# Pairwise angles of an attention block on another formula, with other buffers and another order of the streams

## The edit

The angle comes from another identity: arccos(c) = pi/2 - 2 arctan(c / (1 + sqrt(1 - c^2))), where the factor 1 / (1 + sqrt(1 - c^2)) is sigmoid(-0.5 log(1 - c^2)). GpSimd squares the cosines of each head into a new buffer; ScalarE takes the log of 1 - c^2 and then the sigmoid on two heads at once; GpSimd (even heads) or VectorE (odd heads) multiplies the cosine by it; arctan, log and exp are as before. The two logs, the difference and the tanh are gone. The new buffer holds four heads where the old one for log(1 - cos) held two; the transposed q/k parts of sequence 1 share the storage of the expert weights in return. The streams of the second and the third block have a new order on every engine, and arctan, log and exp are a stream of their own (w). All orders are replaced; of them only a part is shown.

```diff
@@ -154,32 +154,28 @@
...
     "third": {
...
-        "act": ("x3 a2 x1 a1 x1 a5 x2 a4 x1 a3 x1 a1 x1 a2 x1 a3 x2 a2 x3 a1 x1 a1 x2 a3 x1 a6 x1 a27 x1 "
-               "a2 x1 a1 x1 a6 x1 a2 x1 a6 x1 a2 x1 a8 x1 a8 x8 "),
-        "pool": ("a11 x3 a1 x1 a20 "),
...
+        "act": ("x3 a1 x1 a1 x1 a1 x1 w1 a1 w1 x1 w1 x1 w1 a1 w2 x2 a3 x1 w2 x1 w1 x3 w1 x2 w1 x2 w1 a2 x1 a2 w2 x1 "
+               "w1 a1 w3 a3 w6 a4 w5 a1 x2 w1 a3 x1 w1 x1 w3 a1 x2 w1 x1 w1 a3 x1 w6 a4 w6 x8 "),
+        "pool": ("a22 x1 a1 x1 a1 x2 a40 "),
...
@@ -260,17 +256,18 @@
 
     groups = 2 * NG
     make = [("t_make", h, t) for h in range(groups * HG) for t in range(J)]
-    angles, out, loads = [], [], []
+    angles, weights, out = [], [], []
     for g in range(groups):
         h = g * HG
-        angles += [("t_log", h + hh) for hh in range(HG)] + [("t_diff", h + hh) for hh in range(HG)]
-        angles += [(x, g, hf) for x in ("t_tanh", "t_atan", "t_log1", "t_weigh") for hf in range(2)]
+        angles += [("t_square", h + hh) for hh in range(HG)] + [(x, g, hf) for x in ("t_log", "t_part") for hf in range(2)]
+        angles += [("t_ratio", h + hh) for hh in range(HG)]
+        weights += [(x, g, hf) for x in ("t_atan", "t_log1", "t_weigh") for hf in range(2)]
         out += [("t_sum", g, 0), ("t_sum", g, 1), ("t_keys", g, 0), ("t_sum", g, 2), ("t_sum", g, 3), ("t_keys", g, 1),
                 ("t_values", g), ("t_o_turn", g), ("t_o_norm", g)]
     rest = moe_steps() + [("stack", 1)] + ffn_steps(0) + qkv_steps() + [("stack", 2), ("stack", 3)]
     for seq in range(2):
         rest += [("t_bias", seq), ("t_out", seq), ("t_out_add", seq)] + ffn_steps(1 + seq)
-    return {"m": make, "a": angles, "o": out, "x": rest}
+    return {"m": make, "a": angles, "w": weights, "o": out, "x": rest}
 
 
 def program(nc, io):
@@ -311,8 +308,10 @@
         b_qkv = sb("b_qkv", [3 * D])
         b_out = sb("b_out", [D])
 
-        w_1 = sb("w_1", [2, KD, DFF])
-        w_2 = sb("w_2", [2, FE, D])
+        w_12 = sb("w_12", [2 * KD * DFF + 2 * FE * D])
+        w_1 = w_12[:, 0:2 * KD * DFF].rearrange("p (a k f) -> p a k f", a=2, k=KD)
+        w_2 = w_12[:, 2 * KD * DFF:].rearrange("p (a f d) -> p a f d", a=2, f=FE)
+        qk_part_1 = w_12[:].bitcast(BF16)[:, 0:PARTS * 2 * KD * T].rearrange("p (n c t) -> p n c t", n=PARTS, t=T)
         h_in = sb("h_in", [J, D])
         x_res = sb("x_res", [NB, J, D])
         mt = sb("mt", [KD, T])
@@ -415,9 +414,9 @@
         spilled = sem("spilled"); stack_loaded = sem("stack_loaded")
         s_mm = sem("s_mm"); cos_ready = sem("cos_ready")
         t_dve = sem("t_dve"); o_dve = sem("o_dve")
-        logm_done = sem("logm_done"); logp_done = sem("logp_done")
-        diff_pool = sem("diff_pool"); diff_dve = sem("diff_dve")
-        tanh_done = sem("tanh_done"); atan_done = sem("atan_done"); log1_done = sem("log1_done"); s_ready = sem("s_ready")
+        cos_squared = sem("cos_squared"); sin_logged = sem("sin_logged"); part_ready = sem("part_ready")
+        ratio_pool = sem("ratio_pool"); ratio_dve = sem("ratio_dve")
+        atan_done = sem("atan_done"); log1_done = sem("log1_done"); s_ready = sem("s_ready")
         v_ready = sem("v_ready")
         pv_mm = sem("pv_mm"); ot_ready = sem("ot_ready"); ot_turned = sem("ot_turned"); o_norm = sem("o_norm")
         o_turned = sem("o_turned"); o_ready = sem("o_ready"); wo_mm = sem("wo_mm"); x3_ready = sem("x3_ready")
@@ -462,8 +461,8 @@
         p_decay = decay[:].rearrange("p a (b n) t -> p (a b) n t", n=2)
         dx_t = h1[:, 0].rearrange("p f t -> p (f t)").rearrange("p (j c) -> p j c", j=J)
         diag = h1[:, 1].rearrange("p f t -> p (f t)").rearrange("p (m j n t) -> p m j n t", m=2, j=J, n=2)
-        c_sb = w_1[:].rearrange("p a k f -> p (a k f)").rearrange("p (m n t) -> p m n t", m=2, n=2)
-        b_t = w_2[:].rearrange("p a f d -> p (a f d)")[:, 0:J * NS].rearrange("p (j n) -> p j n", n=NS)
+        c_sb = w_12[:, 0:2 * KD * DFF].rearrange("p (m n t) -> p m n t", m=2, n=2)
+        b_t = w_12[:, 2 * KD * DFF:2 * KD * DFF + J * NS].rearrange("p (j n) -> p j n", n=NS)
 
         def u_bank(i):
             return pb[:, 2 * (i % 2):2 * (i % 2) + 2]
@@ -880,11 +879,11 @@
                         dve.tensor_scalar(att["score"][:, g % 2, h % HG, t], pa[:, i % 2], -1.0 + 1e-7,
                                           1.0 - 1e-7, ALU.max, ALU.min).then_inc(cos_ready, 1)
 
-                    def t_diff(h):
+                    def t_ratio(h):
                         if h % 2:
                             s = att["score"][:, h // HG % 2, h % HG]
-                            dve.wait_ge(logp_done, h + 1)
-                            dve.tensor_tensor(s, s, att["log_m"][:, h % 2], ALU.subtract).then_inc(diff_dve, 1)
+                            dve.wait_ge(part_ready, h // 2 + 1)
+                            dve.tensor_tensor(s, s, att["aux"][:, h % HG], ALU.mult).then_inc(ratio_dve, 1)
 
                     def t_sum(g, hh):
 
@@ -953,7 +952,7 @@
                         scan=scan, weigh=weigh, y_gate=y_gate, hand=hand, logits=logits, rank=rank, route_turn=route_turn,
                         seed=seed, up=up, mix=mix, ffn_stats=ffn_stats, ffn_norm=ffn_norm, ffn_take=ffn_take,
                         ffn_gate=ffn_gate, ffn_up=ffn_up, ffn_down=ffn_down, t_stats=t_stats_, t_ln=t_ln, t_take=t_take, t_qkv=t_qkv, t_squares=t_squares, t_sizes=t_sizes,
-                        t_norm=t_norm, t_turn=t_turn, t_make=t_make, t_diff=t_diff, t_sum=t_sum, t_keys=t_keys, t_o_turn=t_o_turn, t_o_norm=t_o_norm,
+                        t_norm=t_norm, t_turn=t_turn, t_make=t_make, t_ratio=t_ratio, t_sum=t_sum, t_keys=t_keys, t_o_turn=t_o_turn, t_o_norm=t_o_norm,
                         t_bias=t_bias, t_out=t_out, t_out_add=t_out_add)
 
 
@@ -1120,29 +1119,25 @@
                         act.activation(ss[:], ss[:], ACT.Exp, scale=-0.5, bias=norm_bias[:, 0:1]).then_inc(rn_ready, 1)
 
 
-                    def t_log(h):
-                        tables.use(LN_EXP)
-                        s = att["score"][:, h // HG % 2, h % HG]
-                        act.wait_ge(cos_ready, J * (h + 1))
-                        if h >= 2:
-
-                            act.wait_ge(diff_dve if h % 2 else diff_pool, h // 2)
-                        act.activation(att["log_m"][:, h % 2], s, ACT.Ln, scale=-1.0, bias=1.0).then_inc(logm_done, 1)
-                        act.wait_ge(logm_done, h + 1)
-                        act.activation(s, s, ACT.Ln, bias=1.0).then_inc(logp_done, 1)
-
                     def pair(g, hf):
                         return att["score"][:, g % 2, 2 * hf:2 * hf + 2]
 
-                    def t_tanh(g, hf):
-                        tables.use(ATAN, SILU)
-                        act.wait_ge(diff_pool, 2 * g + hf + 1)
-                        act.wait_ge(diff_dve, 2 * g + hf + 1)
-                        act.activation(pair(g, hf), pair(g, hf), ACT.Tanh, scale=0.25).then_inc(tanh_done, 1)
+                    def t_log(g, hf):
+                        tables.use(LN_EXP)
+                        x = att["aux"][:, 2 * hf:2 * hf + 2]
+                        act.wait_ge(cos_squared, g * HG + 2 * hf + 2)
+                        act.activation(x, x, ACT.Ln, scale=-1.0, bias=1.0).then_inc(sin_logged, 1)
+
+                    def t_part(g, hf):
+                        tables.use(ATAN)
+                        x = att["aux"][:, 2 * hf:2 * hf + 2]
+                        act.wait_ge(sin_logged, 2 * g + hf + 1)
+                        act.activation(x, x, ACT.Sigmoid, scale=-0.5).then_inc(part_ready, 1)
 
                     def t_atan(g, hf):
                         tables.use(ATAN)
-                        act.wait_ge(tanh_done, 2 * g + hf + 1)
+                        act.wait_ge(ratio_pool, 2 * g + hf + 1)
+                        act.wait_ge(ratio_dve, 2 * g + hf + 1)
                         act.activation(pair(g, hf), pair(g, hf), ACT.Arctan).then_inc(atan_done, 1)
 
                     def t_log1(g, hf):
@@ -1158,7 +1153,7 @@
                     run("act", name, streams, x_rstd=x_rstd, h_rstd=h_rstd, h_norm=h_norm, logits=logits, in_x=in_x,
                         gate_silu=gate_silu, conv_silu=conv_silu, x_proj=x_proj, dt_proj=dt_proj, decay=decay_, dx_turn=dx_turn, diag=diag_,
                         p_decay=p_decay_, c_rows=c_rows, silu=silu, ffn_rstd=ffn_rstd, ffn_gate=ffn_gate, ffn_silu=ffn_silu, t_rstd=t_rstd_,
-                        t_sizes=t_sizes, t_log=t_log, t_tanh=t_tanh, t_atan=t_atan, t_log1=t_log1, t_weigh=t_weigh)
+                        t_sizes=t_sizes, t_log=t_log, t_part=t_part, t_atan=t_atan, t_log1=t_log1, t_weigh=t_weigh)
 
 
                 @block.gpsimd
@@ -1205,13 +1200,21 @@
                             pool.wait_ge(sq_summed, i - 1)
                         pool.tensor_tensor(w.sq[:, j % 2], w.qk[:, j], w.qk[:, j], ALU.mult).then_inc(squared, 1)
 
-                    def t_diff(h):
+                    def t_square(h):
```

(21 more changed lines are left out.)

## What the kernel has to compute

```python
def _l2norm(t):
    n = jnp.sqrt(jnp.sum(t * t, axis=-1, keepdims=True))
    return t / jnp.maximum(n, 1e-12)
qkv = x @ w_qkv.T + b_qkv
q, k, v = jnp.split(qkv, 3, axis=-1)
q = _l2norm(to_heads(q))
k = _l2norm(to_heads(k))
v = to_heads(v)
cos = jnp.einsum('bhsd,bhtd->bhst', q, k)
g_dist = jnp.arccos(jnp.clip(cos, -1.0 + EPS, 1.0 - EPS)) * SPHERE_RADIUS
attn_score = (1.0 + g_dist / BANDWIDTH ** 0.5) ** (-D_INTRINSIC - ALPHA)
n_r = jnp.sum(attn_score, axis=-1)
n_c = jnp.sum(attn_score, axis=-2)
k_tilde = (n_r ** (-A))[..., :, None] * attn_score * (n_c ** (-A))[..., None, :]
probs = k_tilde / jnp.maximum(jnp.sum(k_tilde, axis=-1, keepdims=True), 1e-12)
out = jnp.einsum('bhst,bhtd->bhsd', probs, v)
```

## Baseline

| | before |
|---|---|
| time, median of 3 (us) | 1021.37 (1020.7 to 1065.53) |
| profiled execution, time (us) | not listed apart from the three above |
| profiled execution, span of the slowest core (us) | 980.8 (cores: 975.0 to 980.8) |
| TensorE busy (us) | 703.7 (72%) |
| VectorE busy (us) | 687.5 (70%) |
| ScalarE busy (us) | 618.5 (63%) |
| GpSimd busy (us) | 239.5 (24%) |
| ScalarE table loads | 57, 73.1 us |
| granted TensorE clock, mean of the core | 0.841 |

### Profiler output for the unedited kernel

The page is one execution under the profiler, slowest core; times in us unless marked ns, Lnnn a source line. Parts: engine busy times, 40 slices in busy tenths (PEclk is TensorE's granted clock), DMA queues, the critical chain, the costliest instruction groups (busy, mean ns, idle before and its releaser), DMA issues.

```text
span 980.8 us, 6996 instructions; the slowest of 8 cores (975.0 to 980.8 us)
## 1 busy us (share of the span) xinstructions
PE 703.7 (72%) x2396; PEld 405.7 (41%) x2396; DVE 687.5 (70%) x921; ACT 618.5 (63%) x512; POOL 239.5 (24%) x98
## 2 busy tenths in 40 slices
PE   4778887699999796434999989972437063625877
PEld 2356654446666553232566664531103021202635
DVE  4579996689999999645555747869585747545532
ACT  1787650278644450003689987689999999999010
POOL 0247773023534343201100301113030303030000
PEclk9889998799999897765899999985657586757879
DMA  8100000302221000084122190001700700000000
GB/s 263 22 1 1 0 1 0 87 0 67 84 64 44 1 0 1 0 139 97 43 65 86 44 108 0 1 1 70 80 0 1 86 0 0 1 0 1 21 1 21
DMA packets 18291, 36.82 MB, mean 38 GB/s; under 512 B 2104, under 2 KB 12864, under 8 KB 17872
## 3 DMA queue, kind: packets, MB, share of 16 engines
q1 hardware_dynamic: 18256, 36.38, 17.3%
HBM read 32.17 MB, written 4.19 MB: 37 GB/s over the span
## 4 chain that ended last, share of the span: by engine, by line
PE 26%; ACT 12%; DVE 8%; issue 4%; DMA 2%; POOL 1%; SPq 1%; DVEq 0%; ACTq 0%
PE pb L1382 5%; PE pb L1394 4%; PE pb L1410 4%; PE pb L1427 3%; PE pb L1420 3%; PE pb L1479 2%; ACT score L1151 2%; ACT score L1146 2%; ACT log_m L1130 2%; ACT score L1141 2%; DMA k_stack<-qk_parts 2%; DVE score L880 1%; POOL score L1212 1%; PE pa L1468 1%; ACT score L1156 1%
## 5 line engine op out<-in xcount | busy, mean ns | idle before, releaser
L1212 POOL TENSOR_TENSOR score<-score,log_m 128x2048 f32<-128x2048 f32 x16 | 72.5, 4529 | 366.4 <-ACT score L1132 366.4
L98 ACT ACT_TABLE_LOAD x57 | 73.1, 1283 | 74.1 <-PEq L430 72.5
L1382 PE MATMUL pb<-mt,w 128*128 128x512 f32 x256 | 119.1, 609 | 0.0
L1394 PE MATMUL pb<-w,h 128*128 128x256 f32 x512 | 115.3, 379 | 0.1
L880 DVE TENSOR_SCALAR score<-pa 128x512 f32<-128x512 f32 x128 | 83.6, 684 | 44.1 <-PE pa L1468 33.7
L1394 PEld LDWEIGHTS pb<-w,h 128*128 128x128 f32 x512 | 97.2, 190 | 20.9 <-issue 7.0
L1468 PE MATMUL pa<-q_stack,k_stack 128*128 128x512 bf16 x128 | 54.9, 461 | 70.3 <-DVE score L880 29.9
L1479 PE MATMUL pb<-score,v_n 128*32 128x512 f32 x256 | 41.9, 814 | 81.1 <-DVE v_n L907 81.1
L1130 ACT ACTIVATE log_m<-score 128x2048 f32<-128x2048 f32 x32 | 60.9, 1903 | 21.3 <-DVE score L880 15.8
L1279 PE MATMUL pb<-h 128*128 128x256 f32 x256 | 63.5, 397 | 14.1 <-DVE state L645 9.8
L1382 PEld LDWEIGHTS pb<-mt,w 128*128 128x128 f32 x256 | 49.7, 195 | 55.4 <-issue 52.1
(11 more groups left out here) (192 smaller groups left out, 1353.0 us busy)
## 6 DMA issues: line engine op xcount, KB each, us to landing
w<-in_w SPq DMA_DIRECT2D x32, 512.0 KB, 3.9
q_stack<-qk_parts SPq DMA_DIRECT2D x32, 128.0 KB, 8.7
k_stack<-qk_parts SPq DMA_DIRECT2D x32, 128.0 KB, 9.3
qk_parts<-w_in_xa SPq DMA_DIRECT2D x1, 1536.0 KB, 5.2
qk_parts<-qk_part SPq DMA_DIRECT2D x1, 1536.0 KB, 5.4
w_in_xa<-in_x SPq DMA_DIRECT2D x2, 512.0 KB, 3.6
w_in_xa<-in_w_in SPq DMA_DIRECT2D x1, 1024.0 KB, 7.8
out<-x_res SPq DMA_DIRECT2D x2, 512.0 KB, 3.0
```

Source lines behind the costliest of these rows:

```text
L98: self.act.preload_act_table_set(name)
L1212: pool.tensor_tensor(s, s, att["log_m"][:, h % 2], ALU.subtract).then_inc(diff_pool, 1)
L1382: last = pe.matmul(bank, w_1[:, e % 2, k, f * P:(f + 1) * P], mt[:, k], start=k == 0, stop=k == KD - 1)
L1394: last = pe.matmul(pd[:, j // 2, (j % 2) * D:(j % 2 + 1) * D], h1[:, e % 2, f, j * P:(j + 1) * P], w_2[:, e % 2, f, :], start=f == 0, stop ...
```

## A guess before measuring

ScalarE was taken to bound the third block from 716 us on. Five groups at 6.6 us give 33 us, an earlier start of group three 5 us: 1021.4 - 38 = 983 us, range 967 to 1003.

## On the chip

The edit cost 2.5% of the run time.

| | before | after |
|---|---|---|
| time, median (us) | 1022.88 (1020.7 to 1065.53, 4 runs, with the 3 of above) | 1048.47 (1046.8 to 1048.69, 4 runs) |
| profiled execution, time (us) | not listed | 1048.65 |
| profiled execution, span (us) | 980.8 | 1046.9 (cores: 1036.9 to 1046.9) |
| TensorE busy (us), mean clock of the core | 703.7, 0.841 | 750.8, 0.796 |
| VectorE busy (us) | 687.5 | 738.3 |

The ratio of after to before is 1.0254, 95% interval 1.0231 to 1.0276: slower by 2.5%. Some executions of every kernel here run at a lower clock on one die or both and take some per cent longer (the 1065.53 us above is one); ratios leave them out. ScalarE has the 55 us less that the change takes from it, and the kernel is 26 us slower.

What follows compares the result with a forecast made beforehand.

Steps and rivals of the forecast that it cites:

- ScalarE's own saving: Third block, groups three to seven: ScalarE drops one log and swaps tanh for sigmoid, 6.6 us less per group, 33 us.
- The stall for the product: Between sigmoid and arctan: GpSimd needs 4.5 us a head against ScalarE's 3.6 us other work, twice; about 2 us per group.
- The squares beside arctan, log and exp: GpSimd's work grows to 27.2 us a group, under 40.5; next group's squares fit there if cosines come in time.
- VectorE's work stays the same: Third block: the change leaves VectorE's work unchanged.
- The first three groups give back part of the 20 us: Groups zero to two, where TensorE is busy, yield not the full 20 us; group three starts 5 us earlier.
- The strongest way to a slower end: Squares and clamps come late, GpSimd becomes the chain; 12 us wait in each of eight groups, about 1060 us; slower 0.05.

## Afterwards

### Why the prediction was wrong

The forecast was 983 us, faster by 4%; the kernel is slower by 2.5%. The main cause: the two elementwise steps that the new formula puts on GpSimd and VectorE were priced as nearly hidden, and they are not. Taking them away in turn shows it in the third block, from its start to the last exp: 459 to 469 us before, 484 to 490 us after, 464 us on six of eight cores with the squares left out, 421 to 430 us with squares and products left out. The squares are worth some 23 us and the products some 40 us; together they outweigh the 36 us by which the block without both is shorter than that of the kernel before. In these comparisons TensorE's clock was 0.96 to 1.00 from 80 to 160 us into the block, where the experts run; in the first 80 us it was 0.76 to 0.87 before, 0.76 to 0.81 after and 0.78 to 0.85 without the steps, and a few of the us are that clock.

By stretch: the last five groups were to take 33 us less and took 2 us less (238 us instead of 240). The first three were to be done 5 us earlier and were done some 20 to 30 us later (245 to 252 us into the block instead of 218 to 229). The loss as a whole lies in the first three groups, the missing gain in the last five.

- **ScalarE's own saving: right.** Five groups at a log less each and a sigmoid in place of the tanh were to take 6.6 us less per group. ScalarE's busy time fell from 618.5 to 563.3 us in all and from 234 to 194 us in the last five groups. With neither squares nor products in the way these took 196 us instead of 240, 8.8 us less per group; of these 2 us are the stall for products that the forecast had left in. The logs alone fell by 64 us; five more table loads of 1.28 us (62 instead of 57), which the forecast left out, took 6.4 us back.

- **The stall for the product: the first step that failed.** The forecast gave about 2 us a group, from GpSimd's 4.5 us a head against 3.6 us of other work on ScalarE, took that 4.5 us to stay as it was, and did not look at VectorE's half. The arctans waited 53.2 us in all, and 33 us in the last five groups where 10 were forecast. Before, log and difference went head by head, and between the last log of a pair and its tanh stood the logs of two more heads (7.6 us) or a table load and the other pair's tanh (4.9 us); ScalarE waited 2.1 us before the tanhs, and 5.3 us before logs, for the differences. Now one sigmoid on two heads releases both products at once, only the next sigmoid or arctan (3.6 us) stands between, and the arctan needs both products. They can't run side by side: a VectorE product that met GpSimd's took 2.9 to 6.6 us instead of 2.28, and a GpSimd product that started just behind VectorE's took 6.6 us instead of 4.5, so that a pair is ready no sooner than 6.7 us after its sigmoid. With the squares left out, the waits before the arctans still came to 48 to 50 us. An estimate from the starts and durations of its 16 pairs divides them: 15 us would remain had both products started at once and run undisturbed, which is what the forecast had; some 15 us are the two products holding each other up; 18 to 20 us are late starts in VectorE's queue. Some of these late starts were again VectorE held up by GpSimd (a copy of 128x8 took 4.51 us instead of 0.17 just before a product), others were its order (10 us of wait once, with the product behind a copy that waited for TensorE). With the squares left out and all products on VectorE the products no longer met, and the arctans still waited 41.6 us, now with sixteen more products in VectorE's queue; the third block took 460 us. Whether another order of the streams would keep the gain was not tested.

- **The squares beside arctan, log and exp: the second step that failed.** The forecast compared sums, 27.2 us of GpSimd against 40.5 us a group, and found room. The sum on GpSimd was 206 us (121.1 in squares, 84.9 in products), 25.8 us a group, so it was right; but a square has to be there before the log, and the log now needs both heads of a pair. ScalarE waited 21.3 us before the logs with the squares and 7.7 us with them left out. The kernel before had waited as long there, 21.3 us, mainly for the clamps, so this wait is a gain that did not come rather than a new loss. In the last five groups the squares were worth 10 us (238 us with them, 228 without): ScalarE's 6.0 us of waits before the logs went, and its waits for the layer norm's statistics, which VectorE makes, fell from 4.5 to 1 us. The first three groups ended 245 to 252 us into the block with squares and 236 to 241 us without. That there a log which waits for a square holds up the silu behind it, and with it the experts, is likely from ScalarE's order but was not shown by itself. When GpSimd squared other data that nobody waited for, the block took 473 to 477 us: roughly 9 us of the 23 us are GpSimd's occupation, the rest the wait.

- **VectorE's work stays the same: wrong in its time.** Its instruction count is the same (921), its busy time rose from 687.5 to 738.3 us. The products took 15.3 us more than the differences (54.9 against 39.6 us); nearly all of the rest are short operations that GpSimd held up: the copies of 128x8 took 11.4 us in all instead of 2.7, a maximum on 128x16 8.4 us instead of 1.4, the scaled values 13.3 instead of 7.4, the addition of the output bias once 4.0 us where it takes 1.2.

- **The first three groups give back part of the 20 us: wrong in sign.** The forecast had TensorE's experts limit this stretch and still gave 5 us for an earlier start. Even with no square and no product the stretch ended at 226 us at best, against 218 to 223 before on cores with the better clock; with both it ended at 245 us or later. ScalarE's silus of the experts waited 13 to 18 us for VectorE before and 28 to 38 us in every kernel with the new order of the third block, with or without squares and products; this order, which differs on every engine, was not put back by itself, and so the 5 to 7 us that remain have no shown cause.

- **The strongest way to a slower end** was named as late squares, 12 us in each of eight groups, 1060 us. The kind of wait was right, its size wasn't: squares cost some 3 us a group, and the larger loss stood at the product, to which no such risk was given. A chance of 0.05 for slower was too low for a change that put two more handovers between engines into every group of the engine that sets the pace.

### What to carry to other kernels

When an engine that sets the pace gets lighter by handing a step to another and waiting for it back, price the round trip, not the sum of the other engine's work: when the step is released, where it stands in the other's queue, what it meets there, and what ScalarE has left to do meanwhile. Two steps released by one signal on GpSimd and VectorE ran one after the other (6.7 us for the pair); the same two released 3.8 us apart hardly met (VectorE's took at most 3.0 us instead of 2.3, GpSimd's kept its 4.5). A mean over 16 instructions hides this: 3.4 us was a mixture of 2.28 and up to 6.6 us. Before spans of two traces are compared, look at their clocks and at a stretch that the change doesn't touch.

### What the runs showed of the hardware

- GpSimd and VectorE block each other for whole instructions. A VectorE product of 2.28 us took 2.9 to 6.6 us when it met GpSimd's, and a GpSimd product of 4.52 us took 6.6 us when VectorE's had started 0.04 to 0.05 us before it. Without squares, a VectorE product that started behind GpSimd's took 5.90 us and ended 2.15 us after it:

```profile
817.91 11.13 POOL L1214 TENSOR_TENSOR score<-score,aux 128x2048 f32<-128x2048 f32 x2 [35.48 <-ACT aux L1138]
...
825.29 5.90 DVE L886 TENSOR_TENSOR score<-score,aux 128x2048 f32<-128x2048 f32 x1
```

  Clamps of one PSUM tensor kept their 684 ns with and without GpSimd at work (mean of 128 in the traces before and after). The Trainium skill, "SBUF — State Buffer", section "SBUF: two separate sides", says that VectorE and GpSimd share a pair of ports under an exclusive lock, held for the whole instruction, which a VectorE operation takes in a two-port performance mode, or with two SBUF inputs against a GpSimd operation that reads SBUF. The traces agree: 5.90 us is the 3.75 us to the end of GpSimd's instruction and a product.
- The delay reaches short operations too. A VectorE product of 128x32 took 3.38 us in the kernel after where it takes 0.19 us, and a copy of 128x8 took 4.51 us with the squares left out where it takes 0.17 us (one row from each trace):

```profile
913.93 4.51 DVE L906 COPY v_n<-n_c 128x8 f32<-128x8 f32 x1
...
490.71 3.38 DVE L731 TENSOR_TENSOR r_p<-r_p,r_m 128x32 f32<-128x32 f32 x1
```

- A square on GpSimd (both operands the same tensor) took 3.60 us, a product or difference of two tensors of that size 4.52 us.
- The same program at mean granted clocks of 0.791 to 0.830 instead of 0.839 to 0.846 kept its third block at 458 to 469 us, while its slowest core came 45 us later in all. On the slowest cores the first block took 192 us at a clock of 0.78 instead of 176 at 0.94, the second 300 us at 0.79 instead of 271 at 0.88, with TensorE busy for four fifths of both.
